# A six-stage decoder on one core: routing from shifted logits, early logits placed in other steps, and the wait for a stage's last store

### What is the reference?

```python
# L0 experts (stage 2)
logits = x @ router_w.T
probs = softmax(logits)
topk_vals, topk_idx = top_k(probs, 2)
topk_w = topk_vals / (topk_vals.sum(-1) + 1e-06)
# out = sum over the two of (expert_out[idx] + probs[idx]) * topk_w

# L1 experts (stage 5)
logits = xt @ gate_w.T
scores = softmax(logits)
top_vals, idx = top_k(scores, 2)
weights = scores[idx]

# around each stage
x = layernorm(x + stage(x))
```

### What does the change do?

Three things change. The routing picks the first expert from the shifted logits, where the largest is zero, while ACT computes the exponentials, and the second from the same values; sum, reciprocal and product of the probabilities come later in the chain. The 28 early logits of stage 4 are computed eight at a time at the ends of steps 1, 2 and 3 of the last body but one, and four in step 1 of the last body; those of stage 1 stand in step 1 of the last body. SyncE waits for a stage's last store in stage 5 alone; POOL, in the bias sum of the cross attention stages, and ACT, ahead of the last group's rows in stage 2, wait for the former stage's stores.

```diff
--- before.py
+++ after.py
@@ -148,7 +148,13 @@
 
 def all_stored(c, sp):
 
-    sp.wait_ge(c.y_stored, (c.n0 + NG) * 16 + 16)
+    if c.last:
+        sp.wait_ge(c.y_stored, (c.n0 + NG) * 16 + 16)
+
+
+def stored_before(c, engine):
+
+    engine.wait_ge(c.y_stored, (c.n0 + 1) * 16)
 
 
 def load_late(c, sp):
@@ -485,6 +491,8 @@
     FRONT = ["k", "q", "v"] if tempered else ["k", "v"]
     SIDE = [["k"], ["mlp0", "q"], ["mlp1", "mlp2", "mlp3"], ["v"]] if tempered else [[], ["k"], ["v"], []]
     BIASED, RESIDUAL, NORM, TAIL = ((2, 3), (3, 2), (3, 3), (3, 3)) if tempered else ((1, 2), (2, 0), (2, 1), (2, 3))
+    ROUTED = {(LAST, 1): range(0, c.early)} if tempered else \
+        {(LAST - 1, 1): range(0, 8), (LAST - 1, 2): range(8, 16), (LAST - 1, 3): range(16, 24), (LAST, 1): range(24, c.early)}
     sem, bank = c.sem, c.bank
     memory = ExitStack()
     sb = stage_memory(nc, memory)
@@ -680,6 +688,7 @@
 
             def add_bias(n):
                 rows = rows_of(c, n - n0)
+                stored_before(c, pool)
                 pool.tensor_tensor(rows, rows, w["bo"][:, :].unsqueeze(1).broadcast_to([P, G, P]),
                                    ALU.add).then_inc(xs_biased, 1)
 
@@ -814,11 +823,11 @@
                 for i, name in enumerate(FRONT):
                     project(0, name, i, i % 2)
 
-            def early_logits():
+            def early_logits(some):
 
                 pe.wait_ge(shift_done, B + 1)
-                pe.wait_ge(c.yT_copied, n0 + NG)
-                for b in range(c.early):
+                pe.wait_ge(c.yT_copied, n0 + some[-1] // G + 2)
+                for b in some:
                     pe.matmul(c.bank(0)[:, b * E:(b + 1) * E], c.xT_all[:, b * P:(b + 1) * P], c.router[:, :],
                               start=True, stop=True)
 
@@ -852,9 +861,9 @@
                         pe.wait_ge(outT_copied, at.at(j, TURN + 1) + 2 if values else B + 1)
                         if not values:
                             pe.wait_ge(c.yT_copied, n + 1)
-                        if at.k == LAST:
-                            early_logits()
                         tail_pe(c, pe, n, pv_bank)
+                    if (at.k, j) in ROUTED:
+                        early_logits(ROUTED[at.k, j])
 
             pe.wait_ge(zeros_set, 1)
             if not tempered:
@@ -1110,37 +1119,38 @@
         def spread(values):
             return values[:, :].unsqueeze(2).broadcast_to(wide)
 
-        def pick(values, out):
-
-            dve.tensor_reduce(best[:, :], values[:, :, :], X, ALU.max)
-            dve.drain()
-            dve.tensor_tensor(key[:, :, :], values[:, :, :], spread(best), ALU.is_equal)
-            dve.drain()
-            dve.tensor_tensor(key[:, :, :], key[:, :, :], order, ALU.mult)
-            dve.drain()
+        def first_of_equal(out):
+
             dve.tensor_reduce(best[:, :], key[:, :, :], X, ALU.max)
             dve.drain()
             dve.tensor_tensor(out[:, :, :], key[:, :, :], spread(best), ALU.is_equal)
             dve.drain()
 
+        shifted, w = self.shifted, self.w
         dve.wait_ge(self.logits_done, 1)
         dve.tensor_reduce(best[:, :], logits, X, ALU.max)
         dve.drain()
-        dve.tensor_tensor(self.shifted[:, :, :], logits, spread(best), ALU.subtract).then_inc(self.shift_done, 1)
+        dve.tensor_tensor(shifted[:, :, :], logits, spread(best), ALU.subtract).then_inc(self.shift_done, 1)
+        dve.drain()
+        dve.scalar_tensor_tensor(key[:, :, :], shifted[:, :, :], 0.0, order, ALU.is_equal, ALU.mult)
+        dve.drain()
+        first_of_equal(chosen)
+        dve.scalar_tensor_tensor(left[:, :, :], chosen[:, :, :], -3e38, shifted[:, :, :], ALU.mult, ALU.add)
+        dve.drain()
+        dve.tensor_reduce(best[:, :], left[:, :, :], X, ALU.max)
+        dve.drain()
+        dve.tensor_tensor(key[:, :, :], left[:, :, :], spread(best), ALU.is_equal)
+        dve.drain()
+        dve.tensor_tensor(key[:, :, :], key[:, :, :], order, ALU.mult)
         dve.wait_ge(self.exp_done, 1)
         dve.tensor_reduce(self.total[:, :], probs[:, :, :], X, ALU.add)
         dve.drain()
         dve.reciprocal(self.inverse[:, :], self.total[:, :])
+        first_of_equal(w)
+        dve.tensor_tensor(probs[:, :, :], probs[:, :, :], spread(self.inverse), ALU.mult)
+        dve.tensor_tensor(chosen[:, :, :], chosen[:, :, :], w[:, :, :], ALU.add)
         dve.drain()
-        dve.tensor_tensor(probs[:, :, :], probs[:, :, :], spread(self.inverse), ALU.mult)
-        dve.drain()
-        pick(probs, chosen)
-        dve.scalar_tensor_tensor(left[:, :, :], chosen[:, :, :], -2.0, probs[:, :, :], ALU.mult, ALU.add)
-        dve.drain()
-        pick(left, self.w)
-        dve.tensor_tensor(chosen[:, :, :], chosen[:, :, :], self.w[:, :, :], ALU.add)
-        dve.drain()
-        dve.tensor_tensor(self.w[:, :, :], probs[:, :, :], chosen[:, :, :], ALU.mult)
+        dve.tensor_tensor(w[:, :, :], probs[:, :, :], chosen[:, :, :], ALU.mult)
         dve.drain()
 
 
@@ -1230,6 +1240,8 @@
                 b, p = seq(g, j), g % 2
                 if j == 0 and g >= 2:
                     act.wait_ge(c.y_normed, g - 2 + n0 + 1)
+                if j == 0 and g == NG - 1:
+                    stored_before(c, act)
                 act.activation(rows[:, p, j, :], c.x_all[:, b, :], ACT.Identity, bias=bias[:, b:b + 1]).then_inc(biased, 1)
                 act.wait_ge(high_done, b + 1)
                 if j == 0 and g >= 2:
```

### What did one profiled run look like?

How to read it: one execution, slowest core, us unless ns; L and a number is a source line. 1 busy time by engine, 2 the same in 40 slices (tenths; PEclk the granted TensorE clock), 3 DMA queues, 4 the chain that set the end, 5 groups by cost and what they waited for, 6 DMA issues and landing times. The chain is left out here.

```text
span 2093.7 us, 32821 instructions
## 1 busy us (share of the span) xinstructions
PE 1686.8 (81%) x10715; PEld 1037.8 (50%) x10810; DVE 1468.5 (70%) x2147; ACT 1146.5 (55%) x1973; POOL 1003.7 (48%) x846
## 2 busy tenths in 40 slices
PE   6999999999457777766488888988766989788886
PEld 5777777777335555632133333433324666543433
DVE  3656565556598887254199999999985998556565
ACT  3555555555368887645475566655624776243433
POOL 1222222222247776534267777677764666133333
PEclk9999999999758876788799999999997999799999
DMA  4000000000000000000022221112201100000000
GB/s 140 11 11 15 10 15 10 10 15 11 14 5 12 9 13 6 16 10 21 10 82 81 86 86 66 41 70 81 86 5 49 36 27 21 6 5 5 10 5 15
DMA packets 30950, 64.32 MB, mean 31 GB/s; under 512 B 5319, under 2 KB 18068, under 8 KB 26644
## 3 DMA queue, kind: packets, MB, share of 16 engines
q1 hardware_dynamic: 30868, 63.26, 8.4%
HBM read 48.30 MB, written 2.36 MB: 24 GB/s over the span
## 5 line engine op out<-in xcount | busy, mean ns | idle before, releaser
L1765 POOL TENSOR_TENSOR m_state<-m_state,m_c_wide 128x512 f32<-128x512 f32 x256 | 335.2, 1334 | 134.3 <-DVE m_state L2032 134.3
L235 POOL TENSOR_TENSOR probs<-probs,row_inv 128x512 f32<-128x512 f32 x128 | 130.3, 1039 | 386.1 <-DVE row_inv L443 386.1
L2032 DVE TENSOR_TENSOR_SCAN m_state<-m_decay,psum 128x1024 f32<-128x1024 f32 x128 | 292.6, 2286 | 10.9
L1847 PE MATMUL psum<-m_state,w_ident 128*128 128x512 f32 x512 | 258.0, 626 | 9.7 <-POOL m_state L1765 9.1
L1960 ACT ACTIVATE m_decay<-m_delta,m_minus_a 128x508 f32<-128x508 f32 x256 | 166.8, 709 | 113.8 <-DVE m_state L2032 77.3
L432 DVE TENSOR_REDUCE row_max<-psum 128x4 f32<-128x512 f32 x128 | 87.8, 686 | 200.8 <-PE psum L281 200.7
L669 POOL TENSOR_TENSOR s_probs<-s_probs,s_row_inv 128x1232 f32<-128x1232 f32 x64 | 143.8, 2247 | 110.1 <-DVE s_row_inv L1025 110.0
L787 PE MATMUL psum<-w_ident,s_probs 128*77 128x128 f32 x1024 | 172.3, 312 | 27.6 <-POOL s_probs L669 16.3
L920 ACT ACTIVATE s_probsT<-psum 77x512 f32<-77x512 f32 x256 | 143.7, 588 | 57.5 <-PE psum L787 56.6
L787 PEld LDWEIGHTS psum<-w_ident,s_probs 128*77 128x77 f32 x1024 | 131.2, 168 | 79.6 <-ACT s_probsT L920 34.4
L376 ACT ACTIVATE probs<-probs 128x512 f32<-128x512 f32 x128 | 80.7, 630 | 155.4 <-DVE probs L434 155.4
(11 more groups left out here) (269 smaller groups left out, 3901.3 us busy)
## 6 DMA issues: line engine op xcount, KB each, us to landing
m_c_wide<-m_c_scratch SPq DMA_DIRECT2D x32, 1024.0 KB, 6.5
x_all<-ys SPq DMA_DIRECT2D x40, 256.0 KB, 2.3
ctxTs<-in_ctxT SPq DMA_DIRECT2D x16, 154.0 KB, 2.2
xTs<-in_xT SPq DMA_DIRECT2D x8, 256.0 KB, 2.7
xs<-in_x SPq DMA_DIRECT2D x8, 256.0 KB, 2.7
s_xT<-xT_all SPq DMA_DIRECT2D x8, 256.0 KB, 2.5
out<-ys SPq DMA_DIRECT2D x8, 256.0 KB, 2.3
w_f_w<-in_f_w SPq DMA_DIRECT2D x3, 512.0 KB
```

The costliest lines, as they stand in the source:

```text
L235: pool.tensor_tensor(probs[:, q % 4, :, :], probs[:, q % 4, :, :], row_inv[:, q % 4, :].unsqueeze(2).broadcast_to([P, 4, P]), ALU.mult).th ...
L1765: pool.tensor_tensor(state[:, k % R, i, :], state[:, k % R, i, :], c_wide[:, k // 2 * 2 + i, :], ALU.mult)\
L1847: last = pe.matmul(sum_bank[k % 2][:, :], c.w["ident"][:, :], state[:, k % R, i, :], start=False, stop=(k // 2 == NS // 2 - 1 and i == 1))
L2032: dve.tensor_tensor_scan(state[:, k % R, :, :].rearrange("p i c -> p (i c)"), decay[:, k % RD, :, :].rearrange("p i c -> p (i c)"), drive_ ...
```

### How long did it take before?

| what | value |
|---|---|
| time, median of 3 runs | 2096.48 us (2095.43 to 2100.97) |
| the profiled execution's own time | 2095.48 us |
| its span | 2093.7 us |
| busy, share of the span | PE 81%, DVE 70%, ACT 55%, POOL 48% |
| granted TensorE clock, whole span | 0.912 |
| granted TensorE clock, 1768 to 1782 us (last bodies of stage 4) | 1.00 |
| granted TensorE clock, 1782 to 1794 us (end of stage 4) | 0.57 |
| granted TensorE clock, 1794 to 1804 us (start of stage 5) | 0.50 |
| store of four blocks of rows, from issue to landing, median | 2.3 us |

### What happened to the run time?

Run time stayed within half a per cent, down by 0.36%.

| what | before | after |
|---|---|---|
| time, median of 8 runs each | 2097.82 us | 2090.27 us |
| range of the runs | 2092.43 to 2100.97 us | 2087.10 to 2093.48 us |
| ratio, 95% interval | | 0.9964 (0.9951 to 0.9978) |
| span of the profiled execution | 2093.7 us | 2086.1 us |
| granted TensorE clock, whole span | 0.912 | 0.912 |

The change makes the kernel 7.5 us faster; by the interval it is 4.6 to 10.3 us. PE is TensorE, DVE is VectorE, ACT is ScalarE and POOL is GpSimd.

The account below looks back on a forecast made before the run. The prediction took the hand-overs between stages as the place of gain, with PE the limit at stage 4's end. Its terms, 4 + 3.2 + 1.2 = 8.4 us, gave 2088 us, between 2083 and 2093.

Parts of the forecast that it names:

- the queue of 28 router logits on PE at the end of stage 4: End of stage 4: logits delay the last transposes; placing them earlier wins 7.1 us, net about 4 us.
- The payment: Two batches of eight logits before stage 4's last output projection should push it back by about 3 us together.
- The routing chain: Stages 2 and 5: two of 18 operations, a 0.5 us wait and some drains go; 1.6 us each, 3.2 us.
- The wait for the last store: Stage ends: dropping the wait, 1.8 us behind the store's issue, wins 0.4 us at three boundaries, 1.2 us.
- The overlap: Stage ends: transposes and copy run beside the 1.8 us store wait for nearly as long, leaving 0.4 us per boundary.
- Stage 1's logits: End of stage 1: its own logits start no earlier, so no gain was counted there.
- The strongest way to the other side: Logits at low clock in the bodies, 3.1 us a batch, longer half clock in stage 5: 2097 us, no faster.

### Why was the prediction right, and where its terms were off?

The forecast was 2088 us, with 2083 to 2093 as its range, faster by 8.4 us; the kernel went from 2097.8 to 2090.3 us, 7.5 us faster (ratio 0.9964, 0.9951 to 0.9978).

**The main cause is the queue of 28 router logits on PE at the end of stage 4.** The forecast was that they hold back the last transposes by 7.1 us and that the move pays about 3 us of it back. In the trace after, the transposes start 0.12 us after the last store's issue instead of 7.12 us. The payment was 2.5 us: the first batch of eight logits delayed the next turn by 1.43 us (0.11 us of room before, 1.54 us after), and the second one the last product with the values by a further 1.08 us, since PE had stood idle for 0.55 us there before (the product began 0.09 us after a copy on ACT had ended). That second gap was not in the forecast. A batch took 1.85 us at the full clock, for an estimate of 1.75. The way from the last projection to the store's issue was 0.2 us longer (5.35 for 5.14 us), so the net is 4.3 us, for a forecast of 4. It is 4.3 us against one profile: in two other kernels with the logits in their old place the same stretch was 0.4 and 1.1 us shorter than before, as the 28 logits took 10.35 and 9.63 us for 10.71 us at a higher granted clock (0.59 and 0.64 for 0.57), so 3.2 to 4.5 us is what the profiles support. That the queue counted one for one was shown by computing the logits twice in their old place: they took 11.64 us longer and the kernel 11.5 us (7.1 to 15.9).

**The routing chain** was forecast to lose 1.6 us in each of two stages. It fell from 9.40 to 7.74 us in stage 2 and from 9.30 to 7.39 us in stage 5, 3.6 us together for a forecast of 3.2. Sixteen operations at about 0.5 us from start to start took the place of 18, the wait of 0.48 us for the exponentials is gone, and where no drain stands between two operations the next one starts sooner: the sum of the exponentials began 0.34 us after the product ahead of it, where operations with a drain between them start 0.50 us apart. The engines that wait for the chain (ACT in stage 2, PE in stage 5) started sooner by as much.

**The wait for the last store** was the mis-sized term: 0.4 us at each of three boundaries was forecast, and 0.58 to 0.66 us was won, 1.9 us for 1.2. The overlap was as forecast: the store landed 2.3 us after its issue and the copy behind the transposes ended 1.84 us after it (end of stage 2), a lead of about 0.45 us. What was left out is that the meeting of the engines also got shorter: the next stage's first work came 0.40 us after the store had landed, and without that wait 0.27 us after the copy had ended. One effect was not forecast: with the logits moved, the store ahead of stage 5 would itself have been the last to finish. With the logits moved alone, the next stage's first matmul came 0.6 us later after the transposes than with the full change, so the full gain of the move needs the store's part. The forecast put the store's gain at this boundary at nothing.

**Stage 1's logits** were forecast to start no earlier. They begin 0.2 us ahead of stage 1's last residual sum before and after, and from stage 1's last residual sum to its last copy it is 9.77 us, for 9.60.

**Too much in the sum.** The measured places come to 9.8 us, the measured time to 7.5 us; the interval (4.6 to 10.3 us) holds both, and the two profiles differ by 7.6 us. That 7.5 us lies so near the forecast of 8.4 us is partly luck: in these two profiles every term measured a little more than its forecast, and about 2 us of the sum don't show in the time. Some 0.5 us of that may be owed to the profile of before, which had the slowest end of stage 4 of three. The profiles also show scatter of the size of their gap: identical work in stage 3 took 558.2 us in the profiled execution of before and 561.4 us in that of after, and again 561.1 us in a kernel in which nothing ahead of it was changed. So the gap of the two profiles is no sign of time that the change gave back. Whether a smaller share is given back stays open.

**The single parts as times.** Alone they gave 2.9 us (6.7 less to 0.8 more) for the logits, 1.7 us (4.8 less to 1.5 more) for the routing and 1.5 us (6.1 less to 2.9 more) for the store, each unclear by itself; which part carries how much is known from the timelines, not from these times.

**The strongest way to the other side**, logits at half clock in the bodies and a longer spell of half clock in stage 5, didn't happen. Both batches ran at full clock: the stretch from 1768 to 1782 us was granted 1.00. The spell of half clock around the start of stage 5 got shorter, before

```profile
1783.65:1804.10 20.45, 16.74 (x62) 13.68 (x62) 7.17 (x19) 2.89 (x4) 4.70 (x3) 0.50 0.03 13
```

and after (window, length, busy time of PE, PE's weight loads, DVE, ACT, POOL, then granted clock, DMA share, GB/s)

```profile
1783.90:1797.50 13.60, 9.25 (x31) 6.82 (x31) 7.42 (x26) 2.89 (x4) 4.99 (x3) 0.50 0.05 20
```

and the first 10 us of stage 5 had a mean clock of 0.59, for 0.53 before. Stage 5's first scaled tokens came 5.87 us after its routing chain, for 6.80 us before; as the kernel with the logits computed twice also had 5.87 us, with the old chain, this is no gain of the change.

### What carries over to other kernels?

Look at what stands in an engine's queue ahead of the last operation that the next stage needs: work with early inputs belongs where the engine has gaps or beside a chain on other engines, and what it costs there is its length less the wait that it fills. Taking away one wait at a stage's end is worth little more than its lead over the next wait (here 0.6 us for a lead of 0.45 us), so read all engines that meet there. Size parts of 2 to 4 us in a 2 ms kernel from the starts of the operations around them: run times that scatter by several us can't resolve them. Take these starts from more than one profile, as here one stretch with the same instructions measured 17.04, 17.76 and 18.11 us.

### What was not expected of the hardware?

Stretches with identical work varied by more than the parts of the change: stage 1 from 330.9 to 337.7 us and stage 3 from 558.2 to 563.1 us over six profiled executions. The longest stage 1 had a granted clock of 0.70, the shortest 0.74 (1.00 is 2.4 GHz, 0.50 is 1.2 GHz), with DVE busy for 256.4 and 256.7 us but PE for 232.2 and 247.2 us with the same 2079 matmuls: the difference goes with TensorE's clock. The Trainium skill, "TensorE: Matmul & The Clock Gate", Part 1, says that the number of matmuls that run at the low clock after a kernel's start varies from run to run of one kernel. These six profiles show the like in the middle of a kernel, for stretches with the same work, and here it amounts to 7 us in 331. Whole runs show it too: over the 30 runs of the kernel before, the time falls as the mean granted clock rises (correlation -0.79).

A busy PE did not keep its clock: before the change, the granted clock fell to 0.50 1.5 us after the 28 logits began, and it stayed there while they held PE busy without a gap to their end.
